# Layer 0 of a compressed interaction network as three passes of split pairs, with a remainder step, in a DLRM tower on one Trainium2 core

## The chip, the core and the metric

The kernel runs on one core of a Trainium2 chip. The metric is the device time of one launch in microseconds (us). The core's engines are TensorE (PE; its weight loads are PEld in the profile), VectorE (DVE), ScalarE (ACT), GpSimd (POOL), and SyncE (SP), which here only issues DMAs. Each engine runs its own instructions in order; engines meet through semaphores.

## What is computed

39 tables give 39 embeddings of 16 numbers for each of 1024 samples (X0). Three interaction layers follow, then a small dense tower. Cut to what matters:

```python
def _cin_layer(X0, Xi, W, b):            # W: 128 x (39 * Fi)
    Wr = W.reshape(H, F0_, Fi)
    return jnp.einsum('hjk,bjd,bkd->bhd', Wr, X0, Xi) + b[None, :, None]
e = jnp.stack([tbl_0[ids[:, 0]], ..., tbl_38[ids[:, 38]]], axis=1)   # 1024 x 39 x 16
Xi = e
for W, b in ((W0, b0), (W1, b1), (W2, b2)):
    Xi = _cin_layer(e, Xi, W, b)
    res.append(Xi.sum(axis=2))
h = jnp.concatenate([concatenate(res), dense_ctx], axis=1)
y = relu(relu(h @ W_top1 + b_top1) @ W_top2 + b_top2) @ W_top3
```

All data are float32.

## The kernel before

A point is one (sample, embedding coordinate) pair: 16,384 points. A **tile** is 128 points (128 tiles, `n`), a **chunk** four tiles (32 chunks, `q`; 512 points), a **block** four chunks (8 blocks, `i`; 128 samples). One row of the work order is a **step**: a tile has ten steps `s` (NB = 10), and `at = d*10 + s` is a step's place among the 40 of its chunk (`d` is the tile in its chunk).

**Layer 0** works on products of X0 with X0. DVE makes them as `pairs` (117 rows x 512 points) in T0 = 7 multiplications for a chunk (L677); PE multiplies each by a slice of W0, `w0t`, and sums the seven in bank `l0` (`layer0`, L390). Both operands are float32. ACT rounds the result to `x1hi` (L567), DVE forms the remainder `x1lo` (L683) and sums over the embedding coordinate (L688).

**Layer 1** is the bulk. For each step PE makes a bank of 4 x 128 numbers (3 x 128 in one step of ten) in three passes in the shorter form float32r: high part by high, high by the weights' low part, and low part by high (L410 to L412). Five PSUM banks `y` go round. In six steps of ten DVE scales each bank's 128-column blocks with X0 of the point and adds them to `acc` (L708, L710, L713; 23 such instructions in a tile). In the other four ACT writes the scaled blocks to `prods` (L580), which POOL adds up (L321), folds (L325), joins with `acc` (`total`, L328) and folds again (`x2t`, L333). POOL also issues the table gathers (L304, 39 for a block): three in each of the tiles 0 to 7 of a block and three in each of the tiles 11 to 15, for later blocks.

X0 per point, `e_sc`, comes from `transpose_x0` (L381): four matmuls against every third column of an identity, 39 columns each, then an ACT copy (L546). **Layer 2** and the dense tower use gram matrices of tile results (L421) and are spread over the tiles 0 to 8 of the next block (`tail_steps`: L428 to L463).

**What sets the order.** The loops are written out for each engine over `n` and `s`; the constants say at which `at` work for the next chunk goes in. Before: DVE's products at 0, 4, ..., 24 (`S_PAIR`), PE's layer-0 passes at 6, 10, ..., 30 (`S_MM`), `x1hi` at 32 and `x1lo` at 34. What holds an engine back: PE may write a bank when the step five earlier has been used up (L401 to L405); DVE may begin tile n when POOL has the total of tile n-2 (L700); ACT may overwrite a product bank of tile n when POOL has added that of tile n-1 (L577); PE may begin a chunk when its `x1lo` is there (L396). `x0a` and `x0s` are loaded two chunks ahead by SP.

## Time and profile before

| | us |
|---|---|
| median of 3 runs | 1376.45 |
| lowest and highest | 1373.61, 1376.61 |
| the profiled execution's own time | 1375.65 |
| its span, first to last instruction | 1373.9 |
| PE busy | 1313.0 (96%) |
| POOL busy | 1078.7 (79%) |
| DVE busy | 1022.7 (74%) |
| ACT busy | 754.1 (55%) |

Busy time is the union of an engine's instructions. A matmul's end is modelled, so that instructions on PE overlap in the records; how long one really takes is read from the distance between two starts. A number in brackets at a row's end is the idle time ahead of it and what ended it. The mean granted clock is 0.988 of full speed; each 100 us from 100 to 1300 has 1.00.

### The profile page before, as it was taken

The page shows a single profiled execution, that of the slowest core. Times are in us where ns is not written, and L with a number is a line of the kernel's source. Part 1 is how long each engine was busy: PE and PEld are TensorE (multiplying, and loading weights), DVE is VectorE, ACT ScalarE, POOL GpSimd, SP SyncE. Part 2 cuts the span into 40 slices and gives each one's busy share as a digit, 9 for nine tenths or more (in the row PEclk, how much of TensorE's full clock was granted, in tenths as well). Part 3 has the DMA queues.
Part 4 walks back from the last instruction along what each step waited for, and adds up shares of the span by engine and source line. Part 5 has one row for each costly group of instructions (what it writes and reads, how often), then busy time and mean ns, then how long its engine had stood idle before and what let it go on. Part 6 is the DMA issues. An engine that isn't in the chain of part 4 may idle for free.

```text
span 1373.9 us, 21764 instructions
## 1 busy us (share of the span) xinstructions
PE 1313.0 (96%) x5941; PEld 1013.0 (74%) x5941; DVE 1022.7 (74%) x3266; ACT 754.1 (55%) x2593; POOL 1078.7 (79%) x1090
## 2 busy tenths in 40 slices
PE   2499999999999999999999999999999999999997
PEld 2367677877778777787778777787777877787786
DVE  2178798768887688768877688776887868876881
ACT  2155565456655466546655556555665556655672
POOL 7678888887888878888788878888788886654672
PEclk9699999999999999999999999999999999999999
DMA  9431311113111131213202131111312122021000
GB/s 267 87 110 49 62 59 49 49 38 79 52 53 46 30 79 45 67 52 49 61 25 73 45 78 49 58 41 29 79 53 66 45 25 84 30 71 43 1 1 1
DMA packets 119818, 78.26 MB, mean 57 GB/s; under 512 B 83192, under 2 KB 88832, under 8 KB 119440
## 3 DMA queue, kind: packets, MB, share of 16 engines
q1 hardware_dynamic: 109712, 74.30, 19.4%
q0 software_dynamic: 9984, 2.58, 2.0%
q8 instruction: 47, 0.77, 0.2%
q14 instruction: 75, 0.61, 0.1%
HBM read 72.97 MB, written 3.87 MB: 56 GB/s over the span
## 4 chain that ended last, share of the span: by engine, by line
PE 86%; POOL 7%; DVE 3%; issue 2%; ACT 1%; DMA 1%; SPq 0%; POOLq 0%; DVEq 0%; ACTq 0%
PE y L410 19%; PE y L412 19%; PE y L411 19%; PE l L390 13%; PE tl L435 5%; PE gr L421 5%; POOL e_land L304 5%; DVE acc L713 2%; PE gr L381 1%; POOL psum L321 1%; PE tl L456 1%; PE tl L448 1%; PE tl L445 1%; POOL total L328 1%; POOL psum L325 1%
## 5 line engine op out<-in xcount | busy, mean ns | idle before, releaser
L580 ACT ACTIVATE prods<-y,e_sc 128x128 f32<-128x128 f32 x2048 | 583.5, 372 | 532.1 <-PE y L412 400.0
L713 DVE SCALAR_TENSOR_TENSOR acc<-y,e_sc,acc 128x128 f32<-128x128 f32 x2688 | 738.3, 341 | 183.8 <-PE y L412 181.7
L410 PE MATMUL y<-w1hi,x1hi 128*128 128x512 f32 (+1 forms) x1280 | 594.5, 464 | 6.2 <-DVE acc L713 4.1
L412 PE MATMUL y<-w1hi,x1lo 128*128 128x512 f32 (+1 forms) x1280 | 494.6, 386 | 0.0
L411 PE MATMUL y<-w1lo,x1hi 128*128 128x512 f32 (+1 forms) x1280 | 494.5, 386 | 0.0
L321 POOL TENSOR_TENSOR psum<-psum,prods 128x512 f32<-128x512 f32 x256 | 349.2, 1364 | 126.7 <-ACT prods L580 102.7
L304 POOL DMA_INDIRECT e_land<-in_tbl,ids_sb x312 | 304.9, 977 | 88.6 <-issue 63.8
L410 PEld LDWEIGHTS y<-w1hi,x1hi 128*128 128x128 f32 x1280 | 240.9, 188 | 94.5 <-issue 22.0
L411 PEld LDWEIGHTS y<-w1lo,x1hi 128*128 128x128 f32 x1280 | 241.3, 189 | 76.2 <-issue 35.9
L412 PEld LDWEIGHTS y<-w1hi,x1lo 128*128 128x128 f32 x1280 | 240.2, 188 | 49.0
L390 PE MATMUL l<-pairs,w0t 117*128 117x512 f32 x448 | 230.6, 598 | 0.2 <-DVE pairs L677 0.2
L677 DVE TENSOR_TENSOR pairs<-x0a,x0s 117x512 f32<-117x512 f32 x224 | 201.2, 898 | 21.6 <-DMA x0s<-x_scratch 20.1
L321 POOL TENSOR_TENSOR psum<-prods 128x512 f32<-128x512 f32 x128 | 166.8, 1303 | 29.8 <-ACT prods L580 29.6
L328 POOL TENSOR_TENSOR total<-psum,acc 128x256 f32<-128x256 f32 x128 | 102.8, 803 | 10.0
L708 DVE SCALAR_TENSOR_TENSOR acc<-y,e_sc,b1rep 128x128 f32<-128x128 f32 x128 | 44.2, 345 | 80.2 <-POOL total L328 54.6
L325 POOL TENSOR_TENSOR psum<-psum 128x256 f32<-128x256 f32 x128 | 97.5, 762 | 4.7
L390 PEld LDWEIGHTS l<-pairs,w0t 117*128 117x128 f32 x448 | 85.3, 191 | 20.2 <-issue 3.8
L421 PE MATMUL gr<-diag,x2t 128*128 128x320 f32 x256 | 91.0, 437 | 5.8 <-POOL x2t L333 4.2
L435 PEld LDWEIGHTS tl<-gram,w2T 128*128 128x128 f32 x624 | 84.5, 194 | 13.3 <-issue 5.1
L559 ACT ACTIVATE diag<-e_sc,mask 128x156 f32<-128x156 f32 x256 | 88.3, 435 | 0.0
L435 PE MATMUL tl<-gram,w2T 128*128 128x128 f32 x624 | 86.2, 278 | 0.5 <-ACT dnT L596 0.5
L421 PEld LDWEIGHTS gr<-diag,x2t 128*128 128x128 f32 x256 | 47.7, 189 | 43.6 <-issue 33.1
(57 smaller groups left out, 520.6 us busy)
## 6 DMA issues: line engine op xcount, KB each, us to landing
x0s<-x_scratch SPq DMA_DIRECT2D x224, 234.0 KB
x0a<-x_scratch SPq DMA_DIRECT2D x32, 234.0 KB
e_land<-in_tbl,ids_sb POOLq DMA_INDIRECT x312, 2.4
gram<-in_L_rec_W SPq DMA_DIRECT2D x2, 2496.0 KB, 12.0
x_scratch<-e_land SPq DMA_DIRECT2D x32, 104.0 KB, 3.9
w2T<-in_L_rec_W SPq DMA_DIRECT2D x2, 760.5 KB, 7.9
wt<-in_W_top SPq DMA_DIRECT2D x1, 768.0 KB
w2T<-in_L_rec_W SPq DMA_DIRECT2D x2, 370.5 KB, 7.8
```

The source lines that it names most:

```text
L304: pool.indirect_dma_start(out=e_land[:, f, :], out_offset=None, in_=tables[f], in_offset=bass.IndirectOffsetOnAxis(ap=ids_sb[:, f:f + 1], ...
L321: pool.tensor_tensor(psum4[:, :], left, prods[:, e + 1, :], ALU.add).then_inc(prods_added, 1)
L328: pool.tensor_tensor(total[:, :], psum2[:, :], acc[:, n % 2, :, :].rearrange("p m h -> p (m h)"), ALU.add).then_inc(folded, 1)
L390: pe.matmul(l0[:, :], lhsT=w0t[:, t, :], rhs=pairs[:, m % P_SLOTS, :], start=(t == 0), stop=(t == T0 - 1)).then_inc(l0_mm, 1)
L410: pe.matmul(bank[:, 0:w], lhsT=hi, rhs=w1hi[:, cols], start=True, stop=False)
L411: pe.matmul(bank[:, 0:w], lhsT=hi, rhs=w1lo[:, cols], start=False, stop=False)
L412: pe.matmul(bank[:, 0:w], lhsT=lo, rhs=w1hi[:, cols], start=False, stop=True).then_inc(ready, 1)
L421: pe.matmul(gr[:, 0:TB * JX], lhsT=x2t[:, n % X2_SLOTS, :], rhs=diag[:, q % 2, d, :, :].rearrange("p b j -> p (b j)"), start=True, stop=Tr ...
L435: ins = pe.matmul(tl[:, 0:P], lhsT=w2T[:, j, :], rhs=gram[k % 2][:, j, :], start=(j == 0), stop=(j == F - 1))
L580: ins = act.activation(prods[:, e, j * H:(j + 1) * H], bank[:, j * H:(j + 1) * H], ACT.Copy, scale=e_sc[:, q % 2, d, k * JB + j:k * JB + j ...
L677: dve.tensor_tensor(pairs[:, m % P_SLOTS, :], x0a[:, q % 2, :], x0s[0:PR, t, :], ALU.mult)\
L713: ins = dve.scalar_tensor_tensor(a, yj, x, a, ALU.mult, ALU.add)
```

## The change

1. **Layer 0 in three passes.** W0 is kept as a rounded part `w0hi` (ACT) and a remainder `w0lo` (DVE), both float32r. Each product `pairs` is likewise copied rounded to `phi` by ACT (`round_pairs`) and its remainder `plo = pairs - phi` is made by DVE (`pair_rests`). PE then does `w0hi*phi`, `w0lo*phi`, `w0hi*plo` in place of one float32 matmul.
2. **Places.** Products stay at 0, 4, ..., 24; ACT rounds at 3, 7, ..., 27; DVE's remainder comes at 6, 10, ..., 30; PE's passes move from 6, ..., 30 to 10, ..., 34, four steps behind the remainder; `x1hi` moves from 32 to 36, `x1lo` from 34 to 37.
3. **X0 per point.** The four matmuls of 39 columns become four PE transposes against the full identity of 117 columns; ACT's copy reads every third column.

The diff, cut to its core:

```diff
-S_PAIR, S_MM, EVERY = 0, 6, 4
-S_X1, S_XL = 32, 34
+S_PAIR, S_ROUND, S_REST, S_MM, EVERY = 0, 3, 6, 10, 4
+S_X1, S_XL = 36, 37
...
-                    ins = pe.matmul(gr[:, d * F:(d + 1) * F], lhsT=x0a[:, q % 2, d * P:(d + 1) * P],
-                                    rhs=ident[0:PR, 0:SPT * (F - 1) + 1:SPT], start=True, stop=True)
+                    ins = pe.transpose(gr[:, d * PR:(d + 1) * PR], x0a[:, q % 2, d * P:(d + 1) * P], ident[0:PR, 0:PR])
...
-                pe.wait_ge(pairs_made, m + 1)
-                pe.matmul(l0[:, :], lhsT=w0t[:, t, :], rhs=pairs[:, m % P_SLOTS, :],
-                          start=(t == 0), stop=(t == T0 - 1)).then_inc(l0_mm, 1)
+                if m < T0:
+                    pe.wait_ge(w_lo, 2)
+                pe.wait_ge(p_hi, m + 1)
+                pe.matmul(l0[:, :], lhsT=w0hi[:, t, :], rhs=phi[:, m % P_SLOTS, :], start=(t == 0), stop=False)
+                pe.matmul(l0[:, :], lhsT=w0lo[:, t, :], rhs=phi[:, m % P_SLOTS, :], start=False, stop=False)
+                pe.wait_ge(p_lo, m + 1)
+                pe.matmul(l0[:, :], lhsT=w0hi[:, t, :], rhs=plo[:, m % P_SLOTS, :],
+                          start=False, stop=(t == T0 - 1)).then_inc(l0_mm, 1)
...
-                act.activation(e_sc[:, q % 2, :, :], gr[:, 0:TPC * F].rearrange("p (t j) -> p t j", j=F), ACT.Copy)\
+                act.activation(e_sc[:, q % 2, :, :], gr[:, 0:TPC * PR].rearrange("p (t j r) -> p t j r", j=F, r=SPT)[:, :, :, 0],
+                               ACT.Copy)\
...
+            def round_pairs(q, t):
+                m = q * T0 + t
+                act.wait_ge(pairs_made, m + 1)
+                wait(act, l0_mm, m - P_SLOTS + 1)
+
+                wait(act, p_lo, m - P_SLOTS + 1)
+                act.activation(phi[:, m % P_SLOTS, :], pairs[:, m % P_SLOTS, :], ACT.Copy).then_inc(p_hi, 1)
...
+            for g, (t, n) in enumerate(((0, 4), (4, T0 - 4))):
+                dve.wait_ge(w_hi, g + 1)
+                dve.tensor_tensor(w0lo[:, t:t + n, :], y[g][0:PR, 0:n * P].rearrange("p (t h) -> p t h", h=H),
+                                  w0hi[:, t:t + n, :].bitcast(F32), ALU.subtract).then_inc(w_lo, 1)
...
-                wait(dve, l0_mm, m - P_SLOTS + 1)
+                wait(dve, p_hi, m - P_SLOTS + 1)
+                wait(dve, p_lo, m - P_SLOTS + 1)
...
+            def pair_rests(q, t):
+                m = q * T0 + t
+                dve.wait_ge(p_hi, m + 1)
+                wait(dve, l0_mm, m - P_SLOTS + 1)
+                dve.tensor_tensor(plo[:, m % P_SLOTS, :], pairs[:, m % P_SLOTS, :],
+                                  phi[:, m % P_SLOTS, :].bitcast(F32), ALU.subtract).then_inc(p_lo, 1)
...
+                    if q + 1 < CHUNKS and off == 0 and 0 <= t < T0:
+                        pair_rests(q + 1, t)
```

How instructions stand in a row on DVE in tiles 0 and 1 of the first chunk, before:

```order
L677 TENSOR_TENSOR pairs<-x0a,x0s 117x512
L708 SCALAR_TENSOR_TENSOR acc<-y,e_sc,b1rep 128x128
L710 TENSOR_SCALAR acc<-y,e_sc 128x128
L713 SCALAR_TENSOR_TENSOR acc<-y,e_sc,acc 128x128 x9
L677 TENSOR_TENSOR pairs<-x0a,x0s 117x512
L713 SCALAR_TENSOR_TENSOR acc<-y,e_sc,acc 128x128 x8
L677 TENSOR_TENSOR pairs<-x0a,x0s 117x512
L713 SCALAR_TENSOR_TENSOR acc<-y,e_sc,acc 128x128 x4
L708 SCALAR_TENSOR_TENSOR acc<-y,e_sc,b1rep 128x128
```

The same stretch of DVE, now (line numbers of the changed file: L705 the product, L712 the remainder, L743 to L748 the layer-1 work):

```order
L705 TENSOR_TENSOR pairs<-x0a,x0s 117x512
L743 SCALAR_TENSOR_TENSOR acc<-y,e_sc,b1rep 128x128
L745 TENSOR_SCALAR acc<-y,e_sc 128x128
L748 SCALAR_TENSOR_TENSOR acc<-y,e_sc,acc 128x128 x9
L705 TENSOR_TENSOR pairs<-x0a,x0s 117x512
L748 SCALAR_TENSOR_TENSOR acc<-y,e_sc,acc 128x128 x4
L712 TENSOR_TENSOR plo<-pairs,phi 117x512
L748 SCALAR_TENSOR_TENSOR acc<-y,e_sc,acc 128x128 x4
L705 TENSOR_TENSOR pairs<-x0a,x0s 117x512
L748 SCALAR_TENSOR_TENSOR acc<-y,e_sc,acc 128x128 x4
L712 TENSOR_TENSOR plo<-pairs,phi 117x512
L743 SCALAR_TENSOR_TENSOR acc<-y,e_sc,b1rep 128x128
```

Between the layer-1 groups DVE now has a second full-width instruction for each product, from step 6 on.

On PE, the first layer-0 place of the loop, step 6 of tile 0, and the bank behind it, before:

```order
L412 MATMUL y<-w1hi,x1lo 128x512
L390 MATMUL l<-pairs,w0t 128x512
L410 MATMUL y<-w1hi,x1hi 128x512
L411 MATMUL y<-w1lo,x1hi 128x512
L412 MATMUL y<-w1hi,x1lo 128x512
```

The first such place now, at step 0 of tile 1 (L396 to L399 are layer 0, L419 to L421 layer 1):

```order
L396 MATMUL l<-phi,w0hi 128x512
L397 MATMUL l<-phi,w0lo 128x512
L399 MATMUL l<-plo,w0hi 128x512
L419 MATMUL y<-w1hi,x1hi 128x512
L420 MATMUL y<-w1lo,x1hi 128x512
```

One float32 instruction has become three of the form of layer 1, and its place is four steps later; between `plo` on DVE and its use on PE lie four steps.

## Rows read from the trace of the kernel before

**Rows 1.** The page, part 1: busy time, share of the span, instructions.

```profile
PE 1313.0 (96%) x5941; PEld 1013.0 (74%) x5941; DVE 1022.7 (74%) x3266; ACT 754.1 (55%) x2593; POOL 1078.7 (79%) x1090
```

**Rows 2.** The page, part 4: the chain that ended last, by engine.

```profile
PE 86%; POOL 7%; DVE 3%; issue 2%; ACT 1%; DMA 1%; SPq 0%; POOLq 0%; DVEq 0%; ACTq 0%
```

**Rows 3.** Groups by shape: line engine op | busy us, mean ns | idle before.

```profile
L321 POOL TENSOR_TENSOR psum<-psum,prods 128x512 f32<-128x512 f32 x256 | 349.2, 1364 | 126.7 <-ACT prods L580 102.7 <-POOL psum L321 0.9
...
L390 PE MATMUL l<-pairs,w0t 117*128 117x512 f32 x448 | 230.6, 598 | 0.2 <-DVE pairs L677 0.2
L677 DVE TENSOR_TENSOR pairs<-x0a,x0s 117x512 f32<-117x512 f32 x224 | 201.2, 898 | 21.6 <-DMA x0s<-x_scratch 20.1 <-PE l L390 1.5
...
L328 POOL TENSOR_TENSOR total<-psum,acc 128x256 f32<-128x256 f32 x128 | 102.8, 803 | 10.0
...
L517 ACT ACTIVATE w0t<-y 117x512 f32<-117x512 f32 x1 | 0.6, 597 | 17.7 <-PE y L365 17.7
```

**Rows 4.** Timeline of PE, in setup and in block 3: start us, us, engine, line.

```profile
22.08 7.09 PE L365 MATMUL y<-ident,gram 128*128 128x128 f32 x39 [1.66 <-DMA gram<-in_L_rec_W]
...
588.73 0.99 PE L381 MATMUL gr<-ident,x0a 117*128 117x39 f32 x8
...
596.34 0.40 PE L410 MATMUL y<-w1hi,x1hi 128*128 128x512 f32 x1
...
596.81 0.40 PE L412 MATMUL y<-w1hi,x1lo 128*128 128x512 f32 x1
597.04 1.02 PE L390 MATMUL l<-pairs,w0t 117*128 117x512 f32 x2
597.90 0.83 PE L435 MATMUL tl<-gram,w2T 128*128 128x128 f32 x6
```

**Rows 5.** Busy time by stretch, the four chunks of block 5: stretch, length, engines.

```profile
868.34:910.05 41.71, 41.46 (x194) 31.85 (x193) 31.85 (x104) 22.34 (x79) 36.84 (x37) 1.00 0.18 55
910.05:957.00 46.95, 46.95 (x236) 37.38 (x235) 31.25 (x101) 24.42 (x85) 40.06 (x41) 1.00 0.14 39
957.00:993.70 36.70, 36.70 (x155) 27.60 (x154) 31.70 (x101) 22.96 (x80) 27.55 (x29) 1.00 0.35 74
993.70:1029.67 35.97, 35.97 (x151) 27.43 (x150) 31.95 (x102) 22.71 (x78) 30.80 (x32) 1.00 0.18 51
```

**Rows 6.** The same view, DVE's products (L677) alone, second and last chunk.

```profile
910.05:957.00 46.95, 5.83 (x7) 1.00 0.14 39
...
993.70:1029.67 35.97, 6.90 (x7) 1.00 0.18 51
```

**Rows 7.** Timeline of POOL, tiles 11 to 17 counted from block 5.

```profile
1001.14 0.73 POOL L328 TENSOR_TENSOR total<-psum,acc 128x256 f32<-128x256 f32 x1
...
1032.98 1.29 POOL L321 TENSOR_TENSOR psum<-prods 128x512 f32<-128x512 f32 x1
...
1061.96 0.73 POOL L328 TENSOR_TENSOR total<-psum,acc 128x256 f32<-128x256 f32 x1
```

**Rows 8.** Timeline of DVE, in block 3 and at the start of block 6.

```profile
600.52 0.68 DVE L677 TENSOR_TENSOR pairs<-x0a,x0s 117x512 f32<-117x512 f32 x1
601.12 1.12 DVE L713 SCALAR_TENSOR_TENSOR acc<-y,e_sc,acc 128x128 f32<-128x128 f32 x4
...
1032.62 0.35 DVE L708 SCALAR_TENSOR_TENSOR acc<-y,e_sc,b1rep 128x128 f32<-128x128 f32 x1 [0.71 <-POOL total L328]
1042.68 0.35 DVE L708 SCALAR_TENSOR_TENSOR acc<-y,e_sc,b1rep 128x128 f32<-128x128 f32 x1 [1.84 <-POOL total L328]
```

**Rows 9.** Busy time by stretch, the first chunk of the loop.

```profile
72.96:107.93 34.97, 34.97 (x146) 26.76 (x147) 30.05 (x98) 20.93 (x72) 27.17 (x27) 1.00 0.26 76
```

**Rows 10.** Timeline around layer 0 of the first chunk.

```profile
61.89 0.69 DVE L677 TENSOR_TENSOR pairs<-x0a,x0s 117x512 f32<-117x512 f32 x1 [18.87 <-DMA x0s<-x_scratch]
...
62.64 8.67 PE L390 MATMUL l<-pairs,w0t 117*128 117x512 f32 x14 [0.18 <-DVE pairs L677]
```

More of the change, by code:

```diff
@@ L96, in cin_tower @@
         w0s = x0s[:, :, :].rearrange("p n c -> p (n c)")[:, 0:T0 * PR]
-        w0t = sb("w0t", [PR, T0, H])
+        phi = sb("phi", [PR, P_SLOTS, 512], F32R)
+        plo = sb("plo", [PR, P_SLOTS, 512], F32R)
+        w0hi = sb("w0hi", [PR, T0, H], F32R)
+        w0lo = sb("w0lo", [PR, T0, H], F32R)
         x1hi = sb("x1hi", [P, 2, 512], F32R)
@@ L158, in cin_tower @@
         pairs_made = sem("pairs_made")
+        p_hi = sem("p_hi")
+        p_lo = sem("p_lo")
         l0_mm = sem("l0_mm")
@@ L358, in transpose_weights @@
                     last_use = n_tr - 4
-                    if 2 <= last_use < 2 + NB:
-                        pe.wait_ge(w_lo, last_use - 1)
+                    if 0 <= last_use < 2 + NB:
+                        pe.wait_ge(w_lo, last_use + 1)
                     elif last_use >= 0:
@@ L489, in _ @@
             pe.wait_ge(w_hi, n_tr)
-            pe.wait_ge(w_lo, NB)
+            pe.wait_ge(w_lo, 2 + NB)
             pe.wait_ge(bias_done, 2)
@@ L516, in _ @@
             act.wait_ge(wtr, 1)
-            act.activation(w0t[:, 0:4, :], y[0][0:PR, :].rearrange("p (t h) -> p t h", h=H),
+            act.activation(w0hi[:, 0:4, :], y[0][0:PR, :].rearrange("p (t h) -> p t h", h=H),
                            ACT.Copy).then_inc(w_hi, 1)
             act.wait_ge(wtr, 2)
-            act.activation(w0t[:, 4:T0, :], y[1][0:PR, 0:(T0 - 4) * P].rearrange("p (t h) -> p t h", h=H),
+            act.activation(w0hi[:, 4:T0, :], y[1][0:PR, 0:(T0 - 4) * P].rearrange("p (t h) -> p t h", h=H),
                            ACT.Copy).then_inc(w_hi, 1)
@@ L616, in _ @@
             copy_e_sc(0)
+            for t in range(T0):
+                round_pairs(0, t)
             round_x1(0)
@@ L625, in _ @@
                         copy_e_sc(q + 1)
+                    t, off = divmod(at - S_ROUND, EVERY)
+                    if q + 1 < CHUNKS and off == 0 and 0 <= t < T0:
+                        round_pairs(q + 1, t)
                     if at in DIAG_AT:
@@ L717, in _ @@
                 pair_products(0, t)
+                if t:
+                    pair_rests(0, t - 1)
+            pair_rests(0, T0 - 1)
             split_x1(0)
@@ L726, in _ @@
                         pair_products(q + 1, t)
+                    t, off = divmod(at - S_REST, EVERY)
+                    if q + 1 < CHUNKS and off == 0 and 0 <= t < T0:
+                        pair_rests(q + 1, t)
                     if at == S_XL and q + 1 < CHUNKS:
```

## The prediction

> **What bounds the kernel now.** I read the engines' shares first: PE is busy 96% of the span, and POOL, DVE and ACT 79%, 74% and 55% [rows 1]. The chain agrees, with 86% on PE and 7% on POOL [rows 2]. So time taken from PE counts, as long as the others keep up. A mean of 74% doesn't say that they do, so I read the stretches of one block, chunk by chunk [rows 5]. The chunks of a block last 41.7, 46.9, 36.7 and 36.0 us, since the tower's matmuls of the block before lie in tiles 0 to 8. DVE's work hardly differs: 31.9, 31.3, 31.7 and 32.0 us. In the long second chunk DVE has 15.7 us to spare, in the last 4.0. POOL is the third thing to see. From tile 11 of a block, with three gathers in a tile, it works without a pause: six tile totals take 1061.96 - 1001.14 = 60.8 us, 10.14 us each [rows 7], while the last chunk gives a tile 36.0/4 = 9.0 us. POOL falls behind, and at the start of the next block DVE's first instruction of a tile waits for POOL's total, 0.71 and 1.84 us [rows 8]. PE is busy there for 41.46 of 41.71 us [rows 5]: five banks of lead just cover it.
>
> **Part 1, PE's three passes.** Two float32r passes of 512 columns lie 596.81 - 596.34 = 0.47 us apart, so one is 0.235 at most and three are 0.70 us. The float32 matmul takes 597.90 - 597.04 = 0.86 us (two records, one instruction) [rows 4]. The gain is 0.16 us a place by these rows; with the tightest spacing of such starts, 0.23, it is 0.17. I take 0.175 as the end that favours the change: 7 places x 0.175 = 1.2 us a chunk, and 31 chunks in the loop make 38 us. That is what PE alone would give.
>
> **Part 2, the transposition.** Now 8 records in 0.99 us [rows 4]. PE transposes of 128 columns in setup took 7.09/39 = 0.18 us each, so four are 0.73 us and somewhat less with 117 columns [rows 4]. Between -0.3 and 0 us a chunk; I take -0.05, since the records overlap their neighbours. The ACT copy moves as many elements as before with another step: nothing, between -0.1 and +0.1 us, and ACT has 12 us to spare in every chunk [rows 5].
>
> **Part 3, ACT's rounding.** Seven copies of 117x512. The same shape took 0.597 us [rows 3] (from PSUM; this one reads SBUF), so 4.2 us a chunk on an engine that is busy 22 to 24 us [rows 5]. It is covered by ACT's waits. If ACT stands before a product bank that POOL hasn't freed, the rounding behind it is late and so is DVE's remainder; three steps lie between them, so I give it nothing and keep up to +0.5 us a block.
>
> **Part 4, DVE's remainder.** Seven more instructions of 117x512 with two inputs in SBUF, the kind and size of `pairs`. Alone, `pairs` costs 601.12 - 600.52 = 0.60 us until the next starts [rows 8]. The mean of all is 0.898 [rows 3], and 5.83/7 = 0.83 in the second chunk and 6.90/7 = 0.99 in the last [rows 6]: the product is longer where POOL's additions run beside it. I take the stretch's own mean less the 0.08 by which records overlap: 5.3 us in chunks 0 and 1 and 6.3 in chunks 2 and 3. The other end is 4.2 us (0.60 each). DVE's need becomes 37.2, 36.6, 38.0 and 38.3 us; in a chunk in which it never waits some 0.4 us of restarts go: 37.6 and 37.9 for the last two. This exceeds what PE needs there, 36.7 - 1.2 = 35.5 and 36.0 - 1.2 = 34.8. So **DVE becomes the bound in half of the block**.
>
> By the Trainium skill ("SBUF — State Buffer", Who interferes with whom) a VectorE instruction with two SBUF inputs and a GpSimd instruction that reads SBUF exclude one another for the whole instruction. The trace agrees in kind, 0.68 us alone against 0.99 in the busiest chunk. The rule speaks against this change, as the remainder is of the form that collides; with it the sum is the forecast's, and for a remainder that met nobody it would be that of rival (a).
>
> **Part 5, POOL.** The collision costs POOL too. Its addition alone is 1.29 us [rows 7], the mean 1.364 [rows 3]; its total 0.73 [rows 7] against 0.803 [rows 3]. That is 256 x 0.074 + 128 x 0.073 = 28 us for 224 products, 0.13 us each; with the other additions I take 0.15 (bounds 0 and 0.30). 1.75 remainders a tile add 0.26 us: 10.40 us a tile where POOL runs without pause, 41.6 us for chunk 0 of a block.
>
> **Part 6, the moves.** `x1lo` comes three steps later, so PE's lead over DVE at a chunk's start shrinks. PE needs six banks of 3 x 0.23 us from its last layer-0 place to the next chunk, 4.1 us; rounding and remainder (0.60 and 0.69 us for such shapes [rows 3, 10]) fit into it when ACT and DVE are on time. Where DVE is late anyway PE's stall there costs nothing more. Nothing, up to +0.3 us a chunk. SP's queue has the same DMAs; `x0s` comes free at the same product as before.
>
> **Part 7, start and setup.** `w0lo` is two DVE instructions under the wait for X0, which ends with 18.87 us idle [rows 10]: nothing. The first chunk's seven products meet 8.67 us of PE work [rows 10]. Now DVE must do 14 instructions of 0.69 us = 9.7 us there, and the last remainder waits for its rounding: +0.8 us (0 to +2).
>
> **The sum.** For a block, the largest need of each chunk: chunk 0 POOL 41.6 (PE 41.7 - 1.2 = 40.5); chunk 1 PE 46.9 - 1.2 = 45.7; chunk 2 DVE 37.6; chunk 3 DVE 37.9. Together 162.8 us against 161.3 [rows 5], +1.5. PE's lead of five banks lets DVE fall back by about 1 us in chunks 2 and 3 and make it good in chunk 1, so I take +0.7 us for each of the six blocks 1 to 6: +4.2. Block 0 has no tower work to stretch its chunks; its first takes 35.0 us with DVE busy 30.1 [rows 9], which becomes 35.4 to 36.4, and chunks 1 and 3 lose about 1 and 2 us, less 1 for the lead: +3.5. Block 7 has no gathers, so PE's gain shows in chunks 0 and 1, chunk 2 loses 0.9 and the last chunk holds no layer 0: -1.5. With the start, +0.8 + 3.5 + 4.2 - 1.5 = +7.0 us. The profiled execution took 1375.65 us (span 1373.9 and 1.75 around it), 0.8 below the median, so **1383 us**: the 38 us of PE don't arrive.
>
> **The rivals.**
> (a) *The remainder is cheap.* If it costs 0.60 us and POOL nothing, chunks 2 and 3 need 31.7 + 4.2 = 35.9 and 36.2 us of DVE, less the restarts, 35.5 and 35.8, and chunk 0 falls to POOL's 4 x 10.14 = 40.6: a block takes 157.6 us, -3.7. Six blocks give -22, block 7 -2, block 0 about 0 and the start +0.8: 1353. For it: the layer-1 work from PSUM lies in most of POOL's time and isn't lengthened. Against it: the products, of the same form, average 0.898 us.
> (b) *PE carries it all,* -38 us, 1338. It needs DVE and POOL to have slack wherever PE does; their needs in chunks 0, 2 and 3 [rows 5, 7] speak against it.
> (c) *POOL becomes the bound, markedly slower.* If each remainder costs POOL 0.30 us, its tile grows by 0.53 to 10.67 us. Over the nine tiles from 11 on that is 96 us, where the kernel takes about 87 for them (five of 9.0 and four of 10.4), and lag covers only a part. It decides once POOL's tile passes the 10.4 us of chunk 0. Price: another 7 x 0.27 = 1.9 us a block over seven blocks, +13, and late roundings +0.5 us a block: 1400.
>
> **How the numbers follow.** A measurement of this kernel can tell a difference of about 0.3% (4 us). The forecast (1373 to 1391) has 0.50, (a) 0.24, (b) 0.03, (c) 0.20, and something else slower 0.03. Of the forecast's own half, 0.18 lies within 0.3%, 0.02 below and 0.30 above it. Of (c) and the rest all is slower. So faster 0.29, same 0.18, slower 0.53. The range takes in the forecast, most of (a) and most of (c): 1352 to 1401.
>
> **What the profile after would show.** Right: layer-0 places 0.69 us long on PE; `plo` with a mean of 0.85 to 1.0 us; the last two chunks of a block at 37 to 38 us with DVE busy for nearly all of them, and PE waiting before L419 for DVE; chunk 1 shorter by about 1.2 us; POOL's totals 10.3 to 10.5 us apart at a block's start. Wrong: `plo` near 0.68 us and a last chunk under 36 us (a); PE's share still 96% (b); DVE's waits for POOL's total twice those of now, or POOL's totals over 10.6 us apart (c). The prediction fails above all if DVE can run the extra 5 to 6 us of a chunk in gaps that I take as filled.

## The result, and the profile after

The changed kernel takes **1412.97 us** (median of 4 runs, 1412.11 to 1413.46), where the kernel before took 1375.50 in the same session: a ratio of 1.0273 with a 95% interval of 1.0255 to 1.0291. It is slower by 37 us. The forecast was +7, and 1413 lies above the range. The profiled span is 1411.7 us. The page of the kernel after, busy time and then the chain by engine, beside [rows 1, 2]:

```profile
PE 1297.2 (92%) x6037; PEld 1044.3 (74%) x6037; DVE 1211.0 (86%) x3492; ACT 865.9 (61%) x2817; POOL 1161.2 (82%) x1090
...
PE 35%; DVE 35%; POOL 18%; issue 9%; ACT 2%; DMA 1%; POOLq 0%; SPq 0%; DVEq 0%; ACTq 0%
```

PE had 86% of the chain and now has 35%. DVE has taken up much of it, as forecast; but POOL went from 7% to 18%, and its busy time rose by 82.5 us though it executes the same 1090 instructions. The groups by shape of the kernel after (busy us, mean ns | idle before), beside [rows 3], and then two groups of the kernel before that [rows 3] doesn't show:

```profile
L326 POOL TENSOR_TENSOR psum<-psum,prods 128x512 f32<-128x512 f32 x256 | 361.0, 1410 | 85.2 <-ACT prods L598 56.7
...
L309 POOL DMA_INDIRECT e_land<-in_tbl,ids_sb x312 | 334.1, 1071 | 88.5 <-issue 64.5
...
L712 DVE TENSOR_TENSOR plo<-pairs,phi 117x512 fp32r<-117x512 f32 x224 | 213.9, 955 | 0.1
...
L330 POOL TENSOR_TENSOR psum<-psum 128x256 f32<-128x256 f32 x128 | 122.0, 953 | 4.7
...
L333 POOL TENSOR_TENSOR total<-psum,acc 128x256 f32<-128x256 f32 x128 | 105.6, 825 | 11.1 <-DVE acc L748 1.2
```

```profile
L304 POOL DMA_INDIRECT e_land<-in_tbl,ids_sb x312 | 304.9, 977 | 88.6 <-issue 63.8 <-DVE acc L713 10.1 <-DMA ids_sb<-in_ids 5.4
...
L325 POOL TENSOR_TENSOR psum<-psum 128x256 f32<-128x256 f32 x128 | 97.5, 762 | 4.7
```

The accumulating addition went from 1364 to 1410 ns, the total from 803 to 825, the fold from 762 to 953, and a gather from 977 to 1071. The whole, 82.5 us over 224 remainders, is 0.37 us of POOL for each if all of it is theirs; I had taken 0.15. DVE's busy time rose by 188 us.

The four chunks of block 5 in the kernel after (stretch, length, then busy PE, PEld, DVE, ACT, POOL, the granted clock, DMA), beside [rows 5]; and the twelve tiles in which POOL also issues three gathers each, from the start of one total to the start of the twelfth after it, first before and then after:

```profile
893.17:938.79 45.62, 42.28 (x198) 34.49 (x197) 38.90 (x114) 26.06 (x86) 40.41 (x38) 0.93 0.17 51
938.79:985.23 46.44, 45.54 (x239) 38.10 (x237) 38.29 (x107) 27.62 (x92) 41.48 (x39) 1.00 0.14 40
985.23:1022.78 37.55, 36.40 (x158) 27.94 (x157) 36.85 (x108) 26.58 (x87) 33.11 (x31) 1.00 0.31 72
1022.78:1059.63 36.85, 35.17 (x154) 27.83 (x153) 36.23 (x109) 26.00 (x85) 32.02 (x30) 1.00 0.17 49
...
863.75:995.95 132.20, 126.76 (x607) 103.46 (x606) 116.75 (x337) 83.18 (x275) 117.60 (x109) 0.97 0.18 46
```

```profile
839.80:964.65 124.85, 124.60 (x580) 96.43 (x579) 95.36 (x303) 69.41 (x243) 108.39 (x109) 1.00 0.16 46
```

The chunks took 41.7, 46.95, 36.7 and 36.0 us. Against them the first chunk is 3.9 us longer, chunks 2 and 3 are 0.9 longer each, and chunk 1 is 0.5 shorter. A tile of the gather stretch took 124.85/12 = 10.40 us and takes 132.20/12 = 11.02. POOL is idle for 16.5 of those microseconds before and 14.6 after, most of it short stops between instructions. The stretch grew by 7.4 us: POOL's 9.2 us of longer instructions, less 1.9 of idle time. Before, PE was busy for 124.60 of the 124.85 us, so there POOL and PE were level; after, PE is idle for 5.4 us and POOL waits for no other engine in it, but for 1.4 us ahead of gathers.

What that does at a block's start, as the kernel after shows it: first PE's timeline in the first tile of block 5, then ACT, DVE and POOL there.

```profile
898.92 0.51 PE L419 MATMUL y<-w1hi,x1hi 128*128 128x512 f32 x1 [1.91 <-DVE acc L748]
...
901.34 1.40 PE L430 MATMUL gr<-diag,x2t 128*128 128x320 f32 x2 [1.44 <-ACT e_sc L555]
...
903.39 0.63 PE L421 MATMUL y<-w1hi,x1lo 128*128 128x512 f32 x1
903.82 0.63 PE L419 MATMUL y<-w1hi,x1hi 128*128 128x512 f32 x1
...
899.35 1.14 ACT L598 ACTIVATE prods<-y,e_sc 128x128 f32<-128x128 f32 x4 [4.84 <-POOL psum L326]
900.36 0.65 ACT L579 ACTIVATE phi<-pairs 117x512 fp32r<-117x512 f32 x1
900.88 0.32 ACT L555 ACTIVATE e_sc<-gr 128x156 f32<-128x156 f32 x1
...
897.61 0.35 DVE L743 SCALAR_TENSOR_TENSOR acc<-y,e_sc,b1rep 128x128 f32<-128x128 f32 x1 [1.52 <-POOL total L333]
...
895.40 1.27 POOL L330 TENSOR_TENSOR psum<-psum 128x256 f32<-128x256 f32 x1
896.76 0.72 POOL L333 TENSOR_TENSOR total<-psum,acc 128x256 f32<-128x256 f32 x1
```

Read it from the bottom. POOL's fold takes 1.27 us there, its total comes late, and DVE's first instruction waits for it. ACT waits 4.84 us for a product bank that POOL hasn't freed; behind that wait stand the rounding and the `e_sc` copy, and behind the copy PE's gram matmul. PE stops twice. In [rows 8] DVE's wait was of the same kind, and PE's five banks of lead covered it. Not all of this is the remainder's doing: chunk 0 is as long in the changed kernel with no remainder at all (experiment 2).

The waits of the kernel after (total us, times, longest), and the same three in the kernel before:

```profile
ACT prods L598 <- POOL psum L326: 194.9, 68, 6.0
...
DVE acc L743 <- POOL total L333: 41.1, 36, 2.7
PE y L419 <- DVE acc L748: 30.7, 42, 2.7
```

```profile
ACT prods L580 <- POOL psum L321: 126.1, 50, 4.9
...
DVE acc L708 <- POOL total L328: 54.6, 34, 2.9
...
PE y L410 <- DVE acc L713: 4.1, 4, 1.3
```

ACT waits more for POOL and PE more for DVE. But DVE's waits for POOL's total fell, from 54.6 to 41.1 us: DVE itself is later. In the chunks 2 and 3 of block 5 (985.23 to 1059.63) these are all of DVE's waits:

```profile
DVE acc L743 <- PE y L421: 0.7, 1, 0.7
DVE x1lo L718 <- ACT x1hi L585: 0.6, 1, 0.6
```

There DVE waits 1.3 us in 74.4 and never for POOL. PE waits for DVE there, 2.6 us, and 0.3 for ACT. In these two chunks DVE is the bound, as forecast.

### The profile page after: what moved, and what is told of

Its sections match the earlier page's. It is cut to its first block, busy times and chain, and to the rows that moved or that the text cites. A ratio compares the mean times of both kernels' runs of the same rounds, so it can differ in the third digit from the quotient of the medians.

```text
span 1411.7 us, 22886 instructions
## 1 busy us (share of the span) xinstructions
PE 1297.2 (92%) x6037; PEld 1044.3 (74%) x6037; DVE 1211.0 (86%) x3492; ACT 865.9 (61%) x2817; POOL 1161.2 (82%) x1090
## 4 chain that ended last, share of the span: by engine, by line
PE 35%; DVE 35%; POOL 18%; issue 9%; ACT 2%; DMA 1%; POOLq 0%; SPq 0%; DVEq 0%; ACTq 0%
DVE acc L748 17%; POOL e_land L309 8%; DVE pairs L705 7%; PE y L419 7%; PE y L421 7%; PE y L420 7%; DVE plo L712 7%; POOL psum L326 5%; PE tl L444 3%; PE gr L430 2%; POOL psum L330 2%; POOL total L333 2%; PE l L399 1%; PE l L397 1%; PE l L396 1%
## 5 line engine op out<-in xcount | busy, mean ns | idle before, releaser
L748 DVE SCALAR_TENSOR_TENSOR acc<-y,e_sc,acc 128x128 f32<-128x128 f32 x2688 | 736.3, 339 | 65.7 <-PE y L421 65.1
L419 PE MATMUL y<-w1hi,x1hi 128*128 128x512 f32 (+1 forms) x1280 | 546.6, 427 | 33.8 <-DVE acc L748 30.7
L421 PE MATMUL y<-w1hi,x1lo 128*128 128x512 f32 (+1 forms) x1280 | 499.2, 390 | 0.0
L326 POOL TENSOR_TENSOR psum<-psum,prods 128x512 f32<-128x512 f32 x256 | 361.0, 1410 | 85.2 <-ACT prods L598 56.7
L309 POOL DMA_INDIRECT e_land<-in_tbl,ids_sb x312 | 334.1, 1071 | 88.5 <-issue 64.5
L419 PEld LDWEIGHTS y<-w1hi,x1hi 128*128 128x128 f32 x1280 | 244.2, 191 | 112.0 <-DVE acc L748 56.7
L421 PEld LDWEIGHTS y<-w1hi,x1lo 128*128 128x128 f32 x1280 | 243.2, 190 | 49.6
L705 DVE TENSOR_TENSOR pairs<-x0a,x0s 117x512 f32<-117x512 f32 x224 | 207.8, 928 | 19.2 <-DMA x0s<-x_scratch 19.1
L712 DVE TENSOR_TENSOR plo<-pairs,phi 117x512 fp32r<-117x512 f32 x224 | 213.9, 955 | 0.1
L579 ACT ACTIVATE phi<-pairs 117x512 fp32r<-117x512 f32 x224 | 144.7, 646 | 33.0 <-DVE pairs L705 32.9
L330 POOL TENSOR_TENSOR psum<-psum 128x256 f32<-128x256 f32 x128 | 122.0, 953 | 4.7
L399 PE MATMUL l<-plo,w0hi 117*128 117x512 f32 x224 | 91.3, 408 | 7.4 <-DVE plo L712 7.2
L396 PE MATMUL l<-phi,w0hi 117*128 117x512 f32 x224 | 89.5, 400 | 1.8 <-ACT phi L579 1.8
L397 PE MATMUL l<-phi,w0lo 117*128 117x512 f32 x224 | 89.5, 400 | 0.0
```

Of the source, the lines that this page charges most:

```text
L309: pool.indirect_dma_start(out=e_land[:, f, :], out_offset=None, in_=tables[f], in_offset=bass.IndirectOffsetOnAxis(ap=ids_sb[:, f:f + 1], ...
L326: pool.tensor_tensor(psum4[:, :], left, prods[:, e + 1, :], ALU.add).then_inc(prods_added, 1)
L330: pool.tensor_tensor(psum2[:, :], psum4[:, 0:2 * H], psum4[:, 2 * H:4 * H], ALU.add).then_inc(folded, 1)
L419: pe.matmul(bank[:, 0:w], lhsT=hi, rhs=w1hi[:, cols], start=True, stop=False)
L421: pe.matmul(bank[:, 0:w], lhsT=lo, rhs=w1hi[:, cols], start=False, stop=True).then_inc(ready, 1)
L579: act.activation(phi[:, m % P_SLOTS, :], pairs[:, m % P_SLOTS, :], ACT.Copy).then_inc(p_hi, 1)
```

## The experiments

Each ratio is to the kernel before on the same chip (1374.92 to 1376.54 us there).

### 1. What a remainder costs, by itself

To the kernel before, seven DVE instructions of 117x512 a chunk are added, in the remainder's places, into a scratch tile that nobody reads: once with two inputs in SBUF, once with one.

```diff
+ dve.tensor_tensor(junk[:, m % 2, :], pairs[:, m % P_SLOTS, :], pairs[:, m % P_SLOTS, :], ALU.subtract)
```


> The kernel before plus seven DVE subtractions of 117x512 with two SBUF inputs for a chunk, at the steps 6, 10, ..., 30, into a scratch tile that nobody reads. PE's work stays. Theory A: POOL's instructions grow by 0.3 to 0.4 us for each of the 224, POOL's tile passes 11 us and the time goes to 1400 to 1425 us. Theory D (DVE's own busy time binds and POOL is a bystander): the same time here, but then also for the run with one-input instructions of equal length. Theory C: near 1385.

```diff
+ dve.tensor_reduce(junk[:, m % 2, :], pairs[:, m % P_SLOTS, :].rearrange("p (c o) -> p c o", o=1), AX.X, ALU.add)
```


> As the run before, but the seven added DVE instructions are tensor_reduce over an axis of one, with one SBUF input and as many elements read and written (about 0.68 us each). Theory A: they don't meet POOL, POOL's instructions keep their means, and the time is 1378 to 1386 us. Theory D: 1395 us or more, within 5 us of the run with two inputs.

Measured: with two inputs **1416.99 us** (1.0296, 1.0279 to 1.0313), with one **1382.35 us** (1.0049, 1.0032 to 1.0066). The two-input instructions alone, with no other part of the change, cost more than the whole change; the same count of one-input instructions costs 6.5 us. The groups of the two-input kernel, then of the one-input kernel:

```profile
L323 POOL TENSOR_TENSOR psum<-psum,prods 128x512 f32<-128x512 f32 x256 | 360.5, 1408 | 98.7 <-ACT prods L582 71.3 <-POOL psum L323 0.9
L306 POOL DMA_INDIRECT e_land<-in_tbl,ids_sb x312 | 328.1, 1052 | 88.6 <-issue 62.8 <-DVE acc L721 11.7 <-DMA ids_sb<-in_ids 5.5
...
L686 DVE TENSOR_TENSOR junk<-pairs 117x512 f32<-117x512 f32 x224 | 207.4, 926 | 0.2
...
L327 POOL TENSOR_TENSOR psum<-psum 128x256 f32<-128x256 f32 x128 | 123.0, 961 | 4.6
```

```profile
L306 POOL DMA_INDIRECT e_land<-in_tbl,ids_sb x312 | 304.1, 975 | 88.5 <-issue 63.7 <-DVE acc L721 10.5 <-DMA ids_sb<-in_ids 5.4
...
L686 DVE TENSOR_REDUCE junk<-pairs 117x512 f32<-117x512 f32 x224 | 150.5, 672 | 0.2
...
L327 POOL TENSOR_TENSOR psum<-psum 128x256 f32<-128x256 f32 x128 | 105.7, 826 | 4.7
```

With two inputs POOL's three groups grow as in the changed kernel, and its busy time goes from 1078.7 to 1154.7 us, 0.34 us for each added instruction. With one input the gather and the addition (1368 ns) stay as they were, and the fold goes from 762 to 826. The DVE instruction is 254 ns shorter, which is 57 us of DVE's time over the run, so this pair alone does not tell DVE's share from POOL's. It doesn't tell the number of inputs from the operation either: `tensor_tensor` and `tensor_reduce` differ in both, and no run has a two-input instruction with one operand elsewhere than in SBUF.

### 2. The changed kernel, its remainder made cheap, or left out

```diff
- dve.tensor_tensor(plo[...], pairs[...], phi[...].bitcast(F32), ALU.subtract)
+ dve.tensor_reduce(plo[...], pairs[...].rearrange("p (c o) -> p c o", o=1), AX.X, ALU.add)
```


> The changed kernel with the remainder made by a one-input instruction (tensor_reduce over an axis of one, 0.67 us, reading pairs alone), so plo is the product itself and not the remainder; all passes, roundings, places and waits stay. Theory A (collisions with POOL are the larger part of the loss, about 35 us): 1375 to 1385 us, with POOL's folds back from 0.95 to 0.82 us. Theory C' (the moved places and what hangs on them are the larger part): 1395 us or more.

In the other kernel the body of `pair_rests` and its waits are gone, and the third pass reads `phi`:

```diff
- pe.wait_ge(p_lo, m + 1)
- pe.matmul(l0[:, :], lhsT=w0hi[:, t, :], rhs=plo[:, m % P_SLOTS, :], ...)
+ pe.matmul(l0[:, :], lhsT=w0hi[:, t, :], rhs=phi[:, m % P_SLOTS, :], ...)
```


> The changed kernel without the remainder on DVE; the third pass reads phi once more, so PE's work is the same three passes. Theory A: DVE and POOL are as loaded as before the change, PE is 36 us lighter and the transposition 15 us, but the moved places cost some 14 us, and POOL's pace in chunk 0 of a block holds back the rest: 1350 to 1365 us. Theory C': 1380 us or more. Difference to the one-input run: DVE's own 0.6 us for each remainder, 5 to 20 us.

Measured: **1367.91 us** (0.9946, 0.9929 to 0.9962) and **1369.57 us** (0.9952, 0.9933 to 0.9971). Neither lies in the range of its theory A: the first is below 1375, the second above 1365. A one-input remainder costs the same as none, so some 150 us of DVE's instructions are free there. The two-input form costs 1412.97 - 1367.91 = 45 us more. It adds to both engines: DVE's busy time is 1140.1 us with the cheap remainder and 1211.0 in the changed kernel, POOL's 1101.0 and 1161.2. Counted over the twelve tiles of the gather stretch of block 5 as above, a tile takes 10.40 us before, 10.41 with the cheap remainder, 10.47 and 10.86 in the one- and two-input kernels of experiment 1, and 11.02 in the changed kernel.

Where the 45 us lie is seen chunk by chunk. These are the chunks of block 5 with the cheap remainder:

```profile
865.97:910.13 44.16, 40.12 (x197) 32.68 (x196) 37.54 (x115) 26.01 (x87) 38.80 (x39) 1.00 0.19 53
910.13:955.46 45.33, 45.33 (x239) 38.20 (x237) 36.02 (x107) 27.85 (x92) 39.05 (x39) 1.00 0.16 41
955.46:990.49 35.03, 35.03 (x158) 28.42 (x157) 34.10 (x109) 26.41 (x87) 29.21 (x29) 1.00 0.34 78
990.49:1026.13 35.64, 35.14 (x154) 27.99 (x153) 34.27 (x107) 25.65 (x85) 30.83 (x30) 1.00 0.19 50
```

And the mean over the blocks 1 to 6, in us, from the starts of each chunk's first bank:

| kernel | chunk 0 | chunk 1 | chunk 2 | chunk 3 | 3, 0 and 1 together |
|---|---|---|---|---|---|
| before | 41.95 | 46.94 | 36.71 | 35.97 | 124.9 |
| before, with two-input instructions | 44.37 | 47.12 | 36.71 | 37.89 | 129.4 |
| before, with one-input instructions | 42.69 | 46.94 | 36.71 | 36.02 | 125.7 |
| changed, no remainder | 45.42 | 45.33 | 35.03 | 35.17 | 125.9 |
| changed, one-input remainder | 44.97 | 45.32 | 35.03 | 35.47 | 125.8 |
| changed | 45.56 | 46.65 | 36.99 | 37.02 | 129.2 |

Three things stand in it. Chunk 0 is long, 45.4 us, even in the changed kernel with no remainder at all: what PE gains in the chunks 1 and 3 is more than lost again in chunk 0, and the twelve tiles of the chunks 3, 0 and 1, in which POOL also issues three gathers each, take no less than before. Against the one-input remainder, the two-input form makes these twelve tiles 3.5 us longer (3.7 in experiment 1). And in the changed kernel it makes chunk 2 longer by 2.0 us, where DVE is busy almost without a pause and doesn't wait for POOL. Over six blocks that is 21 and 12 of the 46 us of span between the two; of the rest, 9.5 lie in block 0.

### 3. POOL relieved of most gathers

In both kernels, two of three gathers are left out after block 0.

```diff
- gather(f)
+ if f % 3 == 0: gather(f)
```


> The kernel before with two of three table gathers on POOL left out after block 0 (e_land keeps older rows there). POOL then has 6.1 + 1.3 = 7.4 us of work in a tile in place of 10. Theory A: POOL no longer paces chunk 0; the waits of DVE for the total go to nearly nothing, and PE, which was busy anyway, gains only its few us of idle time: 1364 to 1372 us. The reference for the next run.

> The changed kernel with the same gathers left out. Theory A: with POOL at 8 us a tile the collisions are harmless; chunks 0 and 1 of a block show PE's gain of 1.2 to 1.7 us each and chunks 2 and 3 are bound by DVE: 1345 to 1365 us, below the light kernel before. Theory D (DVE's added time alone explains the slow result): 1395 us or more, above the light kernel before by some 35 us.

Measured: **1363.12 us** for the kernel before with fewer gathers (0.9904, 0.9887 to 0.9920) and **1357.74** for the changed one (0.9871, 0.9854 to 0.9887). With the same gathers gone, one wins 13 us and the other 55, and the order turns: the change is then 5.4 us faster. So the loss against the kernel before needs a full POOL. But PE is relieved of far more than 5.4 us: where PE alone sets the pace a chunk is 1.68 us shorter (36.71 to 35.03 in chunk 2, see the table), which for 31 chunks gives an estimate of 52 us. The first and the last chunk of block 5 in the changed kernel with fewer gathers (same columns as above):

```profile
856.44:895.71 39.27, 39.27 (x197) 32.93 (x196) 35.31 (x112) 26.41 (x86) 32.60 (x29) 1.00 0.20 57
...
976.51:1014.88 38.37, 35.98 (x154) 27.59 (x153) 38.37 (x111) 26.41 (x85) 29.35 (x29) 1.00 0.16 45
```

The first chunk falls from 45.62 to 39.27 us, below the 41.7 of before. In the last one DVE is busy without a pause for 38.37 us: the bound that the prediction gave it (37.9) is real, and costs 2.4 us against the 35.97 of [rows 5].

### 4. The moved places, and ACT's early copy

The kernel before with the new places alone:

```diff
-S_PAIR, S_MM, EVERY = 0, 6, 4
-S_X1, S_XL = 32, 34
+S_PAIR, S_MM, EVERY = 0, 10, 4
+S_X1, S_XL = 36, 37
```


> The kernel before with only the places moved: layer 0 on PE at 10, 14, ..., 34 in place of 6, ..., 30, x1hi at 36, x1lo at 37. Nothing is added. Theory A: within 2 us of before, 1374 to 1378. Theory C (the shorter lead of PE over DVE and ACT at a chunk's start is what costs): 1385 to 1400 us, with PE waiting before the first bank of a chunk for x1lo.

Measured: **1389.69 us** (1.0102, 1.0085 to 1.0119), 14 us for an edit that I had priced at nothing. That is in theory C's range, but PE doesn't wait for `x1lo` there, as theory C had it. The timeline of this kernel in the first tile of block 5, ACT's rows last:

```profile
883.66 0.78 PE L421 MATMUL gr<-diag,x2t 128*128 128x320 f32 x2 [1.09 <-ACT e_sc L546]
...
882.18 1.14 ACT L580 ACTIVATE prods<-y,e_sc 128x128 f32<-128x128 f32 x4 [3.89 <-POOL psum L321]
883.20 0.32 ACT L546 ACTIVATE e_sc<-gr 128x156 f32<-128x156 f32 x1
```

Until now a layer-0 place stood at step 6 of that tile. It gave PE 0.86 us of work while ACT waited for POOL; it has moved to step 10, and PE stands. The obvious cure is to put the `e_sc` copy at step 0, ahead of the product bank that ACT waits for:

```diff
-S_ESC = 3
+S_ESC = 0
```


> The kernel before with the moved places (which alone cost 14 us) and with X0's transposition and copy at steps 0 and 1. In the run with the moved places PE waits 1.09 us before the gram matmul in tile 0 of a block, for ACT's copy e_sc that stands behind a product bank waiting for POOL. Theory E' (that chain is the whole price of the moved places, since the float32 matmul at step 6 had covered it): 1374 to 1380 us. Theory A' (POOL's lag catches PE one step later anyway): 1385 to 1390 us.

> The changed kernel with X0's transposition at step 0 of a chunk and ACT's copy e_sc at step 1, ahead of the product banks and of the rounding, in place of steps 3 and 4. In tile 0 of a block the changed kernel's PE waits 1.4 us before the gram matmul for e_sc, which stands on ACT behind a product bank that waits for POOL. Theory E (this new chain, ACT's copy behind POOL, is a part of the loss): 1.5 us for each of six blocks and part of the time at half clock, 1395 to 1405 us. Theory A alone (POOL's pace is the floor, whatever waits first): within 4 us of the changed kernel, 1409 to 1413.

Measured: **1387.36 us** for the moved places (1.0077, 1.0060 to 1.0094), 2.3 less, and **1411.55** for the changed kernel (1.0268, 1.0251 to 1.0285), 1.4 less. My theory of this stall fell. In the changed kernel with the early copy ACT's waits for POOL rise from 194.9 to 241.4 us, DVE's for POOL's total from 41.1 to 79.4, and PE's for DVE from 30.7 to 40.9: the time is lost elsewhere. So the wait for the `e_sc` copy accounts for some 2 us of the 14; the rest of the price of the moved places is not explained by any run. Here, moving what stands behind a late engine's wait cured next to nothing.

### 5. Transposition, and the gathers spread

The transposition alone, on the kernel before:

```diff
- ins = pe.matmul(gr[:, d * F:(d + 1) * F], lhsT=x0a[...], rhs=ident[0:PR, 0:SPT * (F - 1) + 1:SPT], start=True, stop=True)
+ ins = pe.transpose(gr[:, d * PR:(d + 1) * PR], x0a[...], ident[0:PR, 0:PR])
```


> The kernel before with the transposition of X0 alone changed. In the changed kernel the four transposes take 0.82 - 0.40 = 0.42 us a chunk on PE where the four matmuls took 0.90. Theory A (POOL's collisions with the remainder made the change slow, and the transposition is a plain gain on PE): 31 x 0.48 = 15 us are gone from PE; in chunk 0 of a block POOL's pace holds part of it back, so 1361 to 1368 us. Theory B (the transposition hurts, since ACT's strided copy holds back bank gr and with it the gram matmul): 1376 to 1385 us.

Measured: **1371.98 us** (0.9976, 0.9966 to 0.9985). Chunks 1 to 3 are each about 0.48 us shorter (46.46, 36.23, 35.50), but chunk 0 is 1.3 longer (43.0): in the mean of the blocks 1 to 6 the chunks 3, 0 and 1 together take 125.1 us, for 124.9 before. The likely reading is that PE arrives earlier at tiles where POOL sets the pace, and its lead is spent. The result lies between the ranges of both theories. The other side is to give POOL an even load. The early gathers go from three in each of five tiles to two in each of six, and the rest to the tiles 0 to 8.

```diff
-EARLY = 5
-EARLY_FIELDS = GATHERS * EARLY
+EARLY, EARLY_GATHERS = 6, 2
+EARLY_FIELDS = EARLY_GATHERS * EARLY
...
-                    for m in range(GATHERS):
-                        gather((u - TPB + EARLY) * GATHERS + m)
+                    for m in range(EARLY_GATHERS):
+                        gather((u - TPB + EARLY) * EARLY_GATHERS + m)
```


> The kernel before with the same spread of gathers. Theory A: it keeps only a few us of idle PE at tile 0 of a block, so 1370 to 1375 us: 0 to 0.4% faster. Slower than 1378 would mean that the stores and loads behind the gathers come too late.

> The kernel before with the spread of gathers and the new transposition. Alone the transposition gave 4 us of the 15 that PE had less to do, as chunk 0 of a block grew by 1.3 us (POOL's pace). Theory A: with POOL in time the 0.48 us show in all chunks: 1356 to 1362 us. If something other than POOL holds chunk 0, 1368 us or more.

> The kernel before with the spread of gathers, the new transposition (together 1358) and the early copy of X0. PE waits little for e_sc there (0.7 us in all), so 1355 to 1359 us, the same as without the early copy.

Measured: the spread alone **1371.04 us** (0.9967, 0.9954 to 0.9979); with the transposition **1358.34** (0.9879, 0.9862 to 0.9895); with the early copy as well 1359.84 (0.9885, 0.9868 to 0.9901), no better. The transposition is worth 4 us with the gathers as they were and 12.7 with them spread. **The kernel before with spread gathers and the transposition beats both kernels**, by 16.6 and some 55 us. Its chunks 0 and 3 of block 5:

```profile
856.72:897.29 40.57, 40.57 (x191) 31.56 (x190) 33.35 (x104) 22.78 (x79) 35.51 (x37) 1.00 0.19 57
...
979.98:1015.48 35.50, 35.50 (x148) 26.91 (x147) 32.38 (x102) 22.68 (x78) 31.85 (x33) 1.00 0.18 50
```

PE is busy for all of both.

### 6. The changed kernel with the gathers spread

The same edits on the changed kernel, and last with the one-input remainder of experiment 2:

> The changed kernel with the same 39 gathers a block spread otherwise over POOL's tiles: two in each of the tiles 10 to 15 and three in each of the tiles 0 to 8, where it was three in each of 11 to 15 and 0 to 7. POOL's tile in 11 to 15 falls from 11.0 to 9.6 us. Theory A: POOL comes into the next block some 6 us earlier, tile 0 of a block goes from 14.7 us to 10 or 11, and the time to 1375 to 1395 us. Theory D: within 5 us of the changed kernel.

> The changed kernel with both the spread of gathers and the early copy of X0. Theory A (POOL's collisions and its pace are the floor): a few us below the spread alone, 1392 to 1402 us, still slower than before. If the two chains are separate losses: 1380 to 1392 us.

> The same two edits with the one-input instruction in the remainder's place (plo is then the product, not the remainder). Nothing of the change then collides with POOL, and POOL enters the block in time. Theory A: PE's whole gain can show, 1376 - 36 - 15 = 1325 us and something for DVE, which then has 36 to 37 us of work in chunks of 35: 1335 to 1348 us. If another bound stands behind POOL: 1355 us or more.

Measured: **1400.84 us** (1.0188, 1.0154 to 1.0222), **1407.19** (1.0238, 1.0220 to 1.0255) and **1342.17** (0.9758, 0.9742 to 0.9775). Spreading wins 12 us (its executions lie between 1397 and 1407) and leaves the change slower than before. That is less than theory A's 1375 to 1395, and with the early copy it is above theory A's 1392 to 1402 too. In the mean of the blocks 1 to 6 chunk 0 falls from 45.56 to 42.78 us with the gathers spread, but chunk 2 rises from 36.99 to 38.59. Make the remainder one-input and 65 us go. The first and the last chunk of block 5 in the last kernel:

```profile
848.98:890.57 41.59, 40.39 (x200) 32.58 (x198) 37.15 (x114) 25.89 (x87) 36.95 (x38) 1.00 0.20 56
...
970.96:1005.51 34.55, 34.55 (x156) 28.14 (x155) 34.32 (x108) 26.12 (x86) 31.07 (x30) 1.00 0.18 51
```

Its last chunk is 1.4 us shorter than the 35.97 of [rows 5], though DVE has six more instructions in it; PE never stops there and DVE is busy for 34.3 us. That kernel is not a version to use, since its third pass doesn't multiply the remainder. It is 34 us faster than before, but the gathers and the transposition have a part in that: the kernel before with both and with the early copy took 1359.84. So the three passes, with their rounding, their places and a one-input remainder, are worth 17.7 us of it.

## Why the prediction was wrong

Where the 37.8 us of span are, from the starts of the chunks in both traces: the loop starts at 72.96 before and 72.94 after, so the start costs 0; block 0 takes 157.5 us for 148.6, +8.9; blocks 1 to 6 together +27.8, 4.6 each; block 7 -1.2; what lies behind the loop +2.3.

The forecast for the blocks 1 to 6 beside their measured means (experiment 2's table) shows where it went wrong. Chunk 2: 37.6 us, measured 37.0. Chunks 3, 0 and 1: 37.9 + 41.6 + 45.7 = 125.2, measured 129.2. With a one-input remainder they take 125.8, so the forecast of this stretch fits a kernel in which DVE's remainder costs POOL nothing more. Block 0 was to lose 3.5 us and lost 8.9; with a one-input remainder it loses nothing (148.0 us).

- **Right: slower, and PE's gain doesn't arrive.** A layer-0 place now takes 888.52 - 887.81 = 0.71 us in this timeline of the kernel after (forecast 0.69), against 0.86 [rows 4]:

```profile
887.81 0.40 PE L396 MATMUL l<-phi,w0hi 117*128 117x512 f32 x1
...
888.52 0.39 PE L419 MATMUL y<-w1hi,x1hi 128*128 128x512 f32 x1
```

- **Right: part 4, for the chunks that it named.** `plo` takes 955 ns (forecast 0.83 us in long chunks, 0.99 in busy ones), and chunks 2 and 3 last 36.99 and 37.02 us in the mean where I had 37.6 and 37.9. DVE is the bound there: it waits 1.3 us in the two chunks of block 5. With a one-input remainder, 673 ns, chunk 2 falls to the 35.03 us of PE. So DVE's own lengthened time is a part of the loss, 12 of the 46 us by that chunk alone; it is not the whole, and the larger part lies where POOL works without pause.
- **Wrong, the step that failed: part 5, and how the sum used it.** I gave POOL 0.15 us a product with bounds of 0 and 0.30, from how far the additions' and the total's means lay above their shortest. That left out two groups that grew most: the fold, +191 ns (24 of the 82.5 us), and the gathers, +94 ns each for 312 of them (29 of the 82.5). The whole is 0.37 us. Not all of it is the remainder's: without one POOL is busy for 1093.0 us, which leaves 0.30, and added alone to the kernel before it costs 0.34. All are at least twice what I took. In the gather stretch it is more: POOL's busy time there grew by 117.60 - 108.39 = 9.2 us for twelve tiles with 21 remainders, 0.44 each. I forecast 10.4 us a tile, which is what these tiles already took before; it is 11.02.
- **The same step, in the sum:** it took POOL only in chunk 0, by the largest need of each chunk. POOL works without pause over the twelve tiles of the chunks 3, 0 and 1, so its need there is to be summed over the whole stretch, not chunk by chunk. With a one-input remainder that stretch takes 125.8 us, and 129.2 in the changed kernel.
- **Rival (c), in part.** It had a chance of 0.20, a price of 1400 us and a tile of 10.67 us. POOL's totals are over 10.6 us apart, its one sign; DVE's waits for POOL's total were to be twice those of before, its other sign, and they fell from 54.6 to 41.1 us, since DVE was late itself. What happened is (c) in the gather stretch and the forecast's own part 4 beside it.
- **Wrong: part 6, "Nothing, up to +0.3 us a chunk".** The moved places cost 14 us alone, 0.45 us a chunk, nearly all in chunk 0 (44.07 us in the mean, for 41.95). I had looked only at what the moved passes wait for, not at what they had covered at step 6; but that cover is shown for some 2 us only. What the places cost in the changed kernel was not measured.
- **Wrong: part 2, -0.05 us a chunk.** The four matmuls took 589.54 - 588.73 = 0.81 us from start to next start (0.99 was the length of the records, with their overlap), and the four transpositions take 609.03 - 608.70 = 0.33. That is 0.48 us a chunk, by which the chunks 1 to 3 are shorter in the kernel with the transposition alone, and 15 us in all. The setup's mean of 0.18 us for a transposition mixed two rates: the starts lie 0.21 us apart until 26.40 and mostly 0.11 from 26.58 on, where the granted clock reads 1.00 throughout; why, stays open. In the kernel with spread gathers the transposition was worth 12.7 us.
- **Right: part 3's cover, as far as it was tested.** The 4.5 us of rounding a chunk (646 ns each) have not been taken away by themselves; in experiment 6 they are in a kernel that takes 1342 us.
- **Part 7** gave +0.8 us to the start, which measured 0.

By the Trainium skill ("SBUF — State Buffer", Who interferes with whom), a VectorE instruction with at most one SBUF input, outside its two-port modes, doesn't contend with GpSimd, and one with two SBUF inputs contends with a GpSimd instruction that reads SBUF. The trace agrees for the gathers: with one input they stay at 975 to 984 ns, and with two they go to 1052 and 1071. For the fold it agrees less clearly: 799 and 826 ns with one input, 953 and 961 with two, 762 before. I had cited the rule ahead of the result and weighed it with too low a number. The same section of the Trainium skill says that an earlier probe showed `tensor_copy` holding up a DMA whose descriptors GpSimd makes, and `tensor_tensor` not. Here the measurement differs: the gathers are such DMAs, and their instructions on GpSimd grew by 75 and 94 ns in the mean beside two-input `tensor_tensor` instructions.

What stays open: how the 22 us between the moved places (1389.7) and the changed kernel with a cheap remainder (1367.9) divide between the three passes and the transposition, which weren't run apart there; why the two-input form costs 35, 45 and 65 us in three surroundings; how its cost divides between DVE's longer instructions and POOL's, which no run separates outside chunk 2; and whether it is the second SBUF input or another trait of `tensor_tensor` that does it.

## What to carry to other kernels

When you add an instruction to VectorE, price it on GpSimd too: every instruction of GpSimd that could overlap it, gathers included, and over the whole stretch in which GpSimd has no slack. A two-input instruction in SBUF can lengthen both: here 71 us of VectorE and 60 of GpSimd, while a one-input instruction of 150 us in all cost nothing there, and 6.5 us in the kernel before. Compare stretches chunk by chunk before you name one engine as the cause. And before you make one engine faster, or move its work, ask whether it only arrives earlier at an engine that is late.

## What the runs showed of the hardware

- A two-input DVE instruction of 117x512 lengthens GpSimd's indirect gathers too, from 977 ns in the mean to 1052 (added alone) and 1071 (in the change); a one-input instruction on the same data leaves them at 975.
- A float32 transposition of 117 columns costs PE 0.08 us (0.33 for four, 608.70 to 609.03 in the kernel after), less than the 0.20 of a float32 matmul with 39 moving columns in the same place (0.81 for four, 588.73 to 589.54 before).
- The granted clock fell where PE had stood. In the first tile of block 5, after the stops of 1.91 and 1.44 us, passes lie 903.82 - 903.39 = 0.43 us apart instead of 0.23; the stretch's row (kernel after):

```profile
893.17:907.87 14.70, 11.36 (x41) 8.49 (x40) 10.75 (x33) 6.51 (x22) 13.05 (x13) 0.77 0.03 5
```

The levels are 1.2 and 2.4 GHz. Over the span the mean clock is 0.972 after and 0.988 before, so an estimate of (1 - 0.972) x 1411.7 x 2 = 79 us at the lower level against 33. This is not the cause of the loss: the changed kernel with the early copy has a clock of 0.984 and takes 1411.55 us, and the kernel of experiment 1 with the two-input instructions has 0.986 and is as slow, 1417 us.
